# Feed-forward of a transformer layer by one level of Strassen's identity

## The diff under test

The 2 x 2 block products of the feed-forward are made by Strassen's identity: 7 products in place of 8. A phase `p` covers a block of 1024 tokens with one half of each hidden block's share; it has 12 "quads" for gate and up in turn and 4 for down. A quad gives four output blocks C11, C12, C21, C22 in four PSUM banks from products M1 to M7. Two of the banks are not started empty: VectorE writes M4 minus M5 (and later M1 plus the difference of C12 and C21) into them, and TensorE accumulates on top. Sums of weight blocks are made by GpSimd during attention from int32 weights that DMA casts to bf16, and are written to DRAM (`cw`, 36 units of 128 x 3584 bf16); in the feed-forward they are streamed back through a ring of 4 tiles, and all again for each block of 1024 tokens. Sums of blocks of the normed input are made by GpSimd (`mix_z`), sums of blocks of `h` by VectorE (`mix`). The input block `z7` has one buffer, refilled during the down quads of every second phase. The last chunk's norms move from VectorE to GpSimd.

```diff
+TAIL_END = 12
...
+TURN_ORDER = (0, 4, 1, 5, 2, 6, 3, 7)
+TURN_DVE = {12: (0, 1), 13: (2, 3, 4, 5), 14: (6, 7)}
+PREP = {(0, m): 1 for m in (8, 10, 12, 14)}
+PREP.update({(1, m): 1 for m in range(0, 32, 3)})
+PREP.update({(2, m): 1 for m in (2, 8, 14)})
+PREP_EARLY = len(PREP)
+PREP.update({(4, m): 1 for m in (1, 4, 7, 10, 13)})
+PREP.update({(5, m): 1 for m in range(0, 32, 3)})
+PREP.update({(6, m): 1 for m in (2, 8)})
+UNITS = 36
...
+LEFT = {1: 4, 2: 6, 3: 0, 4: 1, 5: 5, 6: 3, 7: 2}
+RIGHT = {1: 4, 2: 0, 3: 2, 4: 3, 5: 1, 6: 5, 7: 6}
...
+NPHASE = 8
+PER = 16
+NQ = NPHASE * PER
+def quad(q):
+    p, j = divmod(q, PER)
+    if j < 12:
+        return ("g", "u")[j % 2], p, j // 2
+    return "d", p, j - 12
...
+def banks_of(q):
+    if q < TAIL_END:
+        return ((0, 1, 2, 3), (4, 5, 0, 1), (2, 3, 4, 5))[q % 3]
+    return ((6, 7, 0, 1), (2, 3, 4, 5))[(q - TAIL_END) % 2]
+def tenant(q, k):
+    if q >= TAIL_END:
+        return q - 2, k
+    return (q - 2, k + 2) if k <= 2 else (q - 1, k - 2)
...
+    z7 = at("z7", [128, 7, 4, 512], BF16, 0)
+    ring = [at("fw%d" % i, [128, 7, 512], BF16, (28672, 35840, 131072, 176128)[i]) for i in range(4)]
+    hb = [at("hb%d" % i, [128, 7, 512], BF16, 65536 + 7168 * i) for i in range(6)]
+    dw = [at("dw%d" % i, [128, 7, 512], BF16, (108544, 115712, 122880, 139264, 49152, 56320)[i]) for i in range(6)]
...
+            def product(q, m, k, opens, lo, hi, done):
+                kind, p, i = quad(q)
+                out = bank(q, k)
+                for x in range(lo, hi):
+                    if kind == "d":
+                        if m == 5 and i == 0:
+                            pe.wait_ge(d_dw[x], 16 * (p + 1))
+                            pe.wait_ge(S.hs, 4 * (6 * p + x) + 1)
+                        elif m == 4 and i == 0:
+                            pe.wait_ge(S.hm, 4 * (6 * p + x) + 4)
+                        elif m in (1, 7, 6) and i == 0:
+                            pe.wait_ge(S.hs, 4 * (6 * p + x) + {1: 2, 7: 3, 6: 4}[m])
+                        left = hb[x][:, LEFT[m], 128 * i:128 * i + 128]
+                        right = dw[x][:, RIGHT[m], :]
+                    else:
+                        left = ring[(12 * p + 2 * i + (kind == "u")) % 4][:, LEFT[m], 128 * x:128 * x + 128]
+                        right = z7[:, RIGHT[m], x, :]
+                    last = pe.matmul(out, left, right, start=(opens and x == 0), stop=(x == hi - 1),
+                                     skip_group_check=True)
+                if hi == depth(q):
+                    last.then_inc(done, 1)
...
+            def head(q, lo, hi):
+                kind, p, i = quad(q)
+                if lo == 0:
+                    if kind != "d":
+                        r = 12 * p + 2 * i + (kind == "u")
+                        pe.wait_ge(d_r[r % 4], 16 * (r // 4 + 1))
+                        if kind == "g" and i == 0 and p % 2 == 0:
+                            pe.wait_ge(S.tev, 16 * (p // 2 + 1))
+                            pe.wait_ge(S.zs, 20 * (p // 2 + 1))
+                    if q == 1:
+                        pe.wait_ge(S.anc, 8 * NCH)
+                        pe.wait_ge(S.sfo, folds(NCH - 1))
+                    elif q == TAIL_END:
+                        all_emptied(GROUP_NO[NCH, "w", 7])
+                    elif q >= 2:
+                        bank_emptied(pe, *tenant(q, 1))
+                product(q, 5, 1, True, lo, hi, S.m5)
+                if lo == 0 and q >= 2 and q != TAIL_END:
+                    bank_emptied(pe, *tenant(q, 2))
+                product(q, 4, 2, True, lo, hi, S.m4)
+            def middle(q):
+                k = depth(q)
+                pe.wait_ge(S.tc, q + 1)
+                product(q, 3, 1, False, 0, k, S.c12)
+                pe.wait_ge(S.sda, q + 1)
+                product(q, 2, 2, False, 0, k, S.c21)
+                product(q, 1, 3, False, 0, k, S.m1)
+            def finish(q):
+                k = depth(q)
+                pe.wait_ge(S.sdb, q + 1)
+                product(q, 7, 3, False, 0, k, S.c11)
+                product(q, 6, 4, False, 0, k, S.c22)
...
+            for q in range(NQ):
+                kind, p, i = quad(q)
+                middle(q)
+                if kind == "u" and i == 5:
+                    head(q + 1, 0, 4)
+                    finish(q)
+                    head(q + 2, 0, 4)
+                    head(q + 1, 4, 6)
+                elif kind == "d" and i == 0:
+                    head(q + 1, 4, 6)
+                    finish(q)
+                else:
+                    if q + 1 < NQ:
+                        head(q + 1, 0, depth(q + 1))
+                    for what, j in named(TAIL.get(q, "")):
+                        fill(NCH, what, j, 0, TICKS[what])
+                    finish(q)
...
             def turn_z2(c, i):
+                if i == 0:
+                    if c == 0:
+                        v.wait_ge(S.fmm, GROUP_NO[NCH - 1, "k", 7])
+                    else:
+                        v.wait_ge(S.c22, 2 * PER * (c - 1) + PER + 12)
                 v.wait_ge(d_zi[i % 2], n("zi%d" % (i % 2), 64))
-                if (c, i) == (0, 0):
-                    v.wait_ge(S.ztd, 4 * (NCH - 2))
-                v.transpose(turned(z2t[c % 2], i), blocks_of(zi[i % 2][:])).then_inc(S.tev, 1)
+                half, j = divmod(TURN_ORDER[i], 4)
+                for hd in range(2):
+                    to = z7[:, ((0, 2), (3, 1))[hd][half], :, 128 * j:128 * j + 128]
+                    v.transpose(to.rearrange("p c (a j) -> p a c j", a=4),
+                                blocks_of(zi[i % 2][:])[:, :, 4 * hd:4 * hd + 4, :]).then_inc(S.tev, 1)
...
+            def seed_a(q):
+                v.wait_ge(S.tc, q + 1)
+                v.wait_ge(S.m4, q + 1)
+                if q == 0:
+                    v.wait_ge(S.dum, 1)
+                else:
+                    bank_emptied(v, *tenant(q, 3))
+                v.tensor_tensor(bank(q, 3), bank(q, 2), tt[:], ALU.subtract).then_inc(S.sda, 1)
+            def spread(q):
+                v.wait_ge(S.sc2, q + 1)
+                v.wait_ge(S.c21, q + 1)
+                v.tensor_tensor(ss[:], ss[:], bank(q, 2), ALU.subtract).then_inc(S.vd, 1)
+            def seed_b(q):
+                v.wait_ge(S.m1, q + 1)
+                v.wait_ge(S.vd, q + 1)
+                if q:
+                    bank_emptied(v, *tenant(q, 4))
+                v.tensor_tensor(bank(q, 4), bank(q, 3), ss[:], ALU.add).then_inc(S.sdb, 1)
+            def take(q, k):
+                kind, p, i = quad(q)
+                v.wait_ge((S.c12, S.c21, S.c11, S.c22)[k - 1], q + 1)
+                if kind == "u":
+                    if i == 0 and p:
+                        v.wait_ge(S.c22, PER * p)
+                    v.wait_ge(S.silu, 4 * (6 * p + i) + k)
+                    v.tensor_tensor(hb[i][:, (3, 2, 0, 1)[k - 1], :], sg[k - 1][:], bank(q, k),
                                     ALU.mult).then_inc(S.hm, 1)
-                    if c == 0:
-                        for kind, i in named(TAIL_DVE.get(hc, "")):
-                            tail(kind, i)
-                    if hc in TURN_HC and c + 1 < NCH:
-                        turn_z2(c + 1, TURN_HC[hc])
-                for j in range(8):
-                    t, half = divmod(j, 2)
-                    x = n("xf") - 1 if half == 0 else n.now("xf") - 1
-                    if half == 0:
-                        v.wait_ge(d_xf[x % 3], 16 * (x // 3 + 1))
-                    v.wait_ge(S.dmm, 8 * c + j + 1)
-                    y = xr[x % 3][:, 512 * half:512 * half + 512]
-                    v.scalar_tensor_tensor(y, dbank[j % 2][:], 1.0 / (127.0 * 127.0), y, ALU.mult,
-                                           ALU.add).then_inc(S.oadd, 1)
-                    if j in TURN_J and c + 1 < NCH:
-                        turn_z2(c + 1, TURN_J[j])
+                    return
+                tile = i + (0, 4, 0, 4)[k - 1]
+                half = (1, 0, 0, 1)[k - 1]
+                v.wait_ge(d_xf[tile], 16 * (p // 2 + 1))
+                if p % 2:
+                    v.wait_ge(S.oadd, 16 * p)
+                y = xt[tile][:, 512 * half:512 * half + 512]
+                v.scalar_tensor_tensor(y, bank(q, k), 1.0 / (127.0 * 127.0), y, ALU.mult,
+                                       ALU.add).then_inc(S.oadd, 1)
+            def mix(p, i, part):
+                h = hb[i]
+                if part == 0:
+                    v.wait_ge(S.hm, 4 * (6 * p + i) + 4)
+                    v.tensor_tensor(h[:, 5:7, :], h[:, 0:2, :], h[:, 2:4, :], ALU.add).then_inc(S.hs, 1)
+                elif part == 1:
+                    v.tensor_tensor(h[:, 4, :], h[:, 0, :], h[:, 1, :], ALU.add).then_inc(S.hs, 1)
+                elif part == 2:
+                    v.wait_ge(S.hs, 4 * (6 * p + i) + 2)
+                    v.tensor_tensor(h[:, 2, :], h[:, 2, :], h[:, 1, :], ALU.subtract).then_inc(S.hs, 1)
+                else:
```

(240 more changed lines are left out.)

258 lines of the change are left out of this document (111 added, 147 removed).

## The program it belongs to

```python
x = x + attention_block(layernorm(x))            # 16 heads of 64, causal, LayerNorm behind the residual
z = layernorm(x)                                 # x: 16 x 2048 x 1024
gate = einsum('bsd,hd->bsh', z, w_gate / 127)    # w_gate, w_up: 3072 x 1024, int32
up   = einsum('bsd,hd->bsh', z, w_up / 127)
h    = silu(gate) * up
x    = x + einsum('bsh,dh->bsd', h, w_down / 127)
```

## The kernel as it stood

| what | value |
|---|---|
| time, median of 2 runs | 1984.93 us (1983.58 to 1986.28) |
| time of the profiled execution | 1966.25 us |
| span of its slowest core | 1964.7 us (8 cores: 1958.3 to 1964.7) |
| TensorE busy | 1887.1 us, 96% of the span |
| VectorE busy | 866.7 us, 44% |
| ScalarE busy | 851.7 us, 43% |
| GpSimd busy | 60.0 us, 3% |
| moved by DMA | 146.64 MB |
| mean granted TensorE clock, all cores | 0.995 to 0.997 |

### Profiler output for the unedited kernel

One profiled execution on the slowest core, in us unless ns is written; L12 is line 12 of the kernel. 1 busy time (PEld: TensorE's weight loads), 2 busy tenths in 40 slices (PEclk: granted clock), 3 DMA queues, 4 the chain that ended last, 5 costly groups with the idle time before them and its releaser, 6 DMA issues.

```text
span 1964.7 us, 47421 instructions; the slowest of 8 cores (1958.3 to 1964.7 us)
## 1 busy us (share of the span) xinstructions
PE 1887.1 (96%) x18306; PEld 822.6 (42%) x18400; DVE 866.7 (44%) x1510; ACT 851.7 (43%) x1205; POOL 60.0 (3%) x113
## 2 busy tenths in 40 slices
PE   5899999999989999999999999999999999999999
PEld 2344434333434433333344444444444444444444
DVE  3557858566796857547572122121211222112111
ACT  2477887888557787998341110101101011010010
POOL 2000000000000000102200000000000000000000
PEclk9999999999999999999999999999999999999999
DMA  9641514124241412639943102011020110200101
GB/s 160 119 119 55 144 34 125 40 56 119 68 142 55 142 45 66 124 57 186 176 100 110 48 6 102 1 58 50 6 102 1 43 65 6 102 1 33 65 1 54
DMA packets 79849, 146.64 MB, mean 75 GB/s; under 512 B 8848, under 2 KB 37776, under 8 KB 79632
## 3 DMA queue, kind: packets, MB, share of 16 engines
q1 hardware_dynamic: 63936, 114.39, 18.3%
q0 software_dynamic: 15696, 29.20, 9.6%
HBM read 121.37 MB, written 48.23 MB: 86 GB/s over the span
## 4 chain that ended last, share of the span: by engine, by line
PE 84%; ACT 6%; issue 5%; DVE 3%; DMA 1%; ACTq 0%; DVEq 0%; SPq 0%; POOLq 0%
PE p L488 19%; PE s L667 17%; PE p L682 17%; PE s L648 17%; PE s L571 6%; ACT pb L1044 5%; PE p L591 5%; PE p L604 2%; DVE small L693 1%; PE p L533 1%; DVE yb L767 1%; DMA xr<-bet 0%; DMA xr<-x 0%; PE p L542 0%; DVE pb L910 0%
## 5 line engine op out<-in xcount | busy, mean ns | idle before, releaser
L1044 ACT ACTIVATE pb<-s,small 128x1024 bf16<-128x1024 f32 (+3 forms) x640 | 594.3, 984 | 122.2 <-PE s L571 117.8
L1055 ACT ACTIVATE sg<-s 128x512 f32<-128x512 f32 x192 | 114.5, 597 | 822.9 <-PE s L648 822.8
L648 PE MATMUL s<-z2t,fw 128*128 128x512 bf16 x1498 | 360.2, 380 | 2.8 <-issue 1.1
L667 PE MATMUL s<-z2t,fw 128*128 128x512 bf16 x1512 | 360.6, 379 | 1.3
L937 DVE TENSOR_TENSOR hb<-sg,s 128x512 bf16<-128x512 f32 x192 | 132.0, 688 | 486.2 <-PE s L667 472.0
L682 PE MATMUL p<-fw,hb 128*128 128x512 bf16 x1504 | 331.1, 379 | 1.7
L648 PEld LDWEIGHTS s<-z2t,fw 128*128 128x128 bf16 x1536 | 149.8, 98 | 183.8 <-issue 5.2
L682 PEld LDWEIGHTS p<-fw,hb 128*128 128x128 bf16 x1536 | 150.3, 98 | 181.2
L667 PEld LDWEIGHTS s<-z2t,fw 128*128 128x128 bf16 x1536 | 150.3, 98 | 181.1 <-issue 0.2
L571 PE MATMUL s<-qb,kb 64*128 64x512 bf16 (+3 forms) x1280 | 201.7, 353 | 22.0 <-ACT pb L1044 18.6
L591 PE MATMUL p<-pb,vb 128*32 128x512 bf16 (+3 forms) x2560 | 188.6, 350 | 8.0 <-DVE pb L910 7.8
(11 more groups left out here) (68 smaller groups left out, 1095.9 us busy)
## 6 DMA issues: line engine op xcount, KB each, us to landing
xr<-x SPq DMA_DIRECT2D x67, 512.0 KB, 3.8
x<-xr SPq DMA_DIRECT2D x32, 512.0 KB, 3.3
o<-xr SPq DMA_DIRECT2D x31, 512.0 KB, 2.7
xin<-x SPq DMA_DIRECT2D x29, 512.0 KB, 4.4
z<-z2b SPq DMA_DIRECT2D x32, 256.0 KB, 2.8
zi<-z SPq DMA_DIRECT2D x128, 64.0 KB, 2.9
z<-zb SPq DMA_DIRECT2D x24, 256.0 KB, 4.6
zb<-z SPq DMA_DIRECT2D x96, 64.0 KB, 2.1
```

The source lines that it names most:

```text
L648: last = pe.matmul(gbank[hc % 2], wg[hc][:, 128 * dc:128 * dc + 128], z2t[c % 2][:, dc, :], start=(dc == 0), stop=(dc == 7))
L667: last = pe.matmul(ubank[hc % 2], wu[hc][:, 128 * dc:128 * dc + 128], z2t[c % 2][:, dc, :], start=(dc == 0), stop=(dc == 7))
L1044: a.activation(pb[step % NPB][:, :, 0:w], spair[step % 2][:, :, 0:w], ACT.Exp, bias=bias[g % 2][:, pr:pr + 1], scale=0.125).then_inc(S.ex, 1)
L1055: a.activation(sg[hc % 2][:], gbank[hc % 2], ACT.Silu, scale=1.0 / 127.0).then_inc(S.silu, 1)
```

## Measured

Change in run time: +8.2%.

| | before | after |
|---|---|---|
| time, median | 1974.30 us (10 runs) | 2141.16 us (11 runs) |
| ratio, 95% interval | 1 | 1.0817 (1.0762 to 1.0872) |
| span of the profiled execution | 1964.7 us | 2117.1 us |
| first and last scores matmul | 53.0 and 943.9 us | 53.6 and 1127.5 us |
| feed-forward, first to last weight load | 946.3 to 1960.9 us | 1130.3 to 2113.2 us |

The kernel became 8% slower. (In five of the eleven runs after, the cores of a die had a lower clock; they are left out of the ratio.) The last two lines of the table split the span, and the two parts went opposite ways: attention grew by 183.6 us, the feed-forward shrank from 1014.6 to 982.8 us. Together that is +152 us, the difference of the spans.

A forecast was written before the change was run, and what follows sets the result against it. The prediction took the feed-forward to be bound by TensorE alone and summed 1985 - 125 + 8 + 30 + 5 + 2 = 1905 us, slightly less with more DMA cost back: 1902 us, 8 times in 10 within 1870 to 1950 us.

The forecast's parts named there:

- attention costs 5 to 10 us for GpSimd's work and its DMA: In attention, GpSimd's work beside a busy VectorE and its extra DMA were to add 5 to 10 us.
- something given back: Chunk 7's weight loads, with the DMA engines full at 204 GB/s, were to give back some of attention's added cost.
- The second part of the same step: In attention, GpSimd's work beside a busy VectorE was counted within the 5 to 10 us of added cost.
- The removal of 576 matmuls at 0.217 us, 125 us: In the feed-forward, 4,608 matmuls become 4,032, saving 125 us, all on the path that sets the end.
- VectorE's seeds: Inside feed-forward phases, each seed has one or two products of cover; few waits, 8 us in all at turns to down quads.
- The rival of 1.2 us lost in each of 128 quads: ScalarE copy, VectorE seed and TensorE late in every quad: 154 us back, time 2055 us; slower by over 2%: 0.06.
- The refill of the input block, 30 us: Refilling z7: uncovered transposes wait for reloads, late VectorE seeds and GpSimd's last sums; about 10 us each, three times.
- Sum of the feed-forward: Feed-forward terms: 125 us removed, against 8 us at turns to down quads, 30 us refill and 2 us at the end.

## Looking back

### Why the prediction was wrong

The forecast was 1902 us, faster; measured were 2141 us, 8% slower. The main cause of the outcome: GpSimd's preparation of the weight blocks was not done when attention needed the space and the queue. Attention ended 184 us later. A unit of the preparation (its share of the weights loaded, combined by five sums and stored) took 17.3 us because its loads were issued only behind the stores of the unit before, and TensorE stood for 82.3 us and for 43.2 us. With nothing changed but the place of the load calls, into the middle of the sums, both waits were gone, attention ended 88 us sooner and the time fell to 1.036 of the kernel before. Without any preparation it was 0.999.

- **The step that failed** was the term "attention costs 5 to 10 us for GpSimd's work and its DMA", less something given back. It measured 184 us. It was sized as a side effect and never as a deadline: 36 units on one in-order engine, each with a load, five sums and a store, and two places where other work waits for them. The changed kernel's code showed all of it (the waits on the stores' semaphores ahead of the K and V copies, and the call of the next load behind the stores). No row of before has a GpSimd sum, so its duration was unknown and should have been bounded: one sum took 1.15 us where VectorE's 512-column product between SBUF tiles took 0.42.
- **The second part of the same step**, that GpSimd works beside a busy VectorE at little cost, failed too. With the waits out of the way, the kernel with the sums had 43 us more of attention than the one without them. VectorE's operations that read two SBUF tiles grew (the mask of the diagonal tiles from 285 to 482 ns in the mean), its scaling of one SBUF tile grew from 807 to 898 ns, and a copy from PSUM of 512 columns stayed at 0.68 us. A GpSimd sum grew in turn, from 1.15 up to 2.1 us. It is not a slower rate: in the changed kernel 220 of the 256 masks took under 0.3 us as before, and 34 took 0.4 to 1.29 us, each beside a GpSimd sum of some 1.15 us. The Trainium skill, in "SBUF — State Buffer", section "Who interferes with whom", says that the port pair which VectorE and GpSimd share is an exclusive lock, and that a VectorE instruction with two SBUF inputs contends with a GpSimd instruction that reads SBUF. The trace of the changed kernel agrees, with 285 ns for the median mask and 1287 ns for the longest. With the loads issued in the middle of the sums 15 masks took 1.6 to 3.2 us, each across two sums in a row: there the wait was longer than one sum, and what part of the 43 us comes from that order is open.
- **"Something given back" by the weight loads that leave chunk 7** did not show. Even without any preparation the last 160 scores weight loads took 103 us, against 86 us before: the first input block is made in that stretch, now of 1024 tokens in place of 512, and VectorE waited 9.4 us for one of its reloads. The forecast had no term for it.
- **The removal of 576 matmuls at 0.217 us, 125 us**, was right in mechanism and size: a chunk of 576 took 124.3 us, a phase of 504 without refill and tail 111 to 114 us, and 109.9 us where the input block was never refilled.
- **VectorE's seeds** (the partial results it writes into PSUM banks before TensorE adds to them) **keep up within a phase**: right. The rival of 1.2 us lost in each of 128 quads did not occur; a quad of 28 matmuls in the steady phases took 6.04 us in the median, 28 times 0.216. A few quads in the middle of such a phase took up to 1.8 us more.
- **The refill of the input block, 30 us**, was of the right mechanism and too small: 45 us. Each time TensorE waits some 5 us for VectorE's seed behind the transposes and 5.5 us for GpSimd's last sum. Beside these waits the granted clock was lower (0.95 over such a phase, 1.00 over those without refill and tail); what that adds was not separated.
- **The first phase was not priced.** It took 159.6 us, 48 more than a plain one, where the first chunk before took 144.6, 20 more than a plain one: 28 us. GpSimd did the last norms there, at 3.8 us for a scaling of 1024 columns against VectorE's 0.81, and VectorE sat 8.2 us waiting for a residual tile, behind which TensorE waited 8.4 us. No run takes the norms back to VectorE, so their part in the 28 us is not shown.
- **Sum of the feed-forward**: forecast 125 - 8 - 30 - 2 = 85 us gained, measured 32: of 93 us lost, 45 went to the refill, 28 to the first phase and 20 to the rest, where 10 were forecast. The range failed with attention; but even a free preparation would have left no gain of 2%. The feed-forward's 32 us are 1.6% of the span, and without preparation the kernel stood at 0.999. (That kernel's weights were other numbers, but its feed-forward took 986 us, as long as the 983 to 987 us with the real ones.)

What stays open: why the loads of a unit landed in 6 to 7 us while the core stood still, and in 9 to 13 us for ten units while it worked (19 us for the very first). What part of the 30 us that loading and storing the units added to attention is DMA waiting and what part GpSimd's queue was not separated either.

### What to carry to other kernels

Work "moved to an idle engine" needs a schedule check, not a load check: count the units, take the time of one from load to store as the program orders it, and hold the sum against the first instruction that waits for the last of them. On an in-order queue every later small job (here a DMA of beta) inherits the delay. Issue the next load before the work on this one is done, and expect VectorE's operations on two SBUF tiles to grow beside GpSimd sums (here from 0.285 to up to 3.2 us), above all where TensorE waits for their result.

### What the hardware showed

- GpSimd: an addition of two 128 x 512 bf16 tiles in SBUF took 1.15 us alone (VectorE's product of the same size 0.42), an f32 addition of 1024 columns 2.36 us (VectorE 1.22), and a scaling by per-partition scalars of 1024 f32 columns into bf16 3.77 us (VectorE 0.81). The Trainium skill, in "GPSIMD Engine Reference", section "4.1 Engine selection", puts two-input operations at about 2 times VectorE and one-input ones near line rate; the f32 addition agrees with 1.9, the bf16 addition is 2.7, and the scaling, at 4.7, does not agree: the measurement decides.
- VectorE combining 512 f32 columns of one PSUM bank with an SBUF tile into another bank took 0.70 us, hardly more than its copy of 512 columns from PSUM to SBUF (0.68).
- VectorE's mask of 256 bf16 columns from two SBUF tiles took at most 0.29 us without GpSimd sums. Beside them it took up to 1.29 us in the changed kernel and up to 3.18 us across two sums in a row.
- In the long hole the granted clock of TensorE fell to 0.50, the 1.2 GHz level, with no matmul in 70 us. It cost next to nothing after it: the 80 scores weight loads with the hole took 137.8 us, those of before 54.4, which is the 82.3 us of the wait and 1 us more. The stretch in the middle of the hole (stretch, its length, TensorE, weight loads, VectorE, ScalarE, GpSimd, clock, DMA):

```profile
330.00:400.00 70.00, 0.00 (x0) 0.00 (x0) 0.00 (x0) 0.00 (x0) 37.24 (x44) 0.50 0.41 98
```
